# Attention in units of 512 queries of two heads instead of 1024

## The diff under test

A unit is 512 queries of both heads: 32 maxima over 1024 keys and 64 scores, where it was 64 and 128; there are 128 units instead of 64. A step takes two key tiles' scores of one head where it took two query halves of one key tile. A unit's output is 256 columns wide. Maxima run 12 steps ahead of their unit instead of 16. Exponentials are kept for 8 key tiles of 512 queries instead of 4 of 1024. In the last unit, and in the last 12 steps of the one before, a step scores both heads of one key tile. `RED`, the number of maxima of a unit, also sets how many the stage before finds for the first one. The steps of the next stage are woven into the last unit at other places, and the first reciprocals' stores are issued a unit earlier.

```diff
-QB = 512
-NQ = 2
-QU = NQ * QB
+QU = 512
 TI = QU // P
-CW = 2 * QB
+CW = 1024
 CQ = S // CW
 RED = 2 * TI * CQ
...
-    NX = 4
-    LAG = 2
-    QUAD = 2 * NQ
-    TILES = KT * QUAD
-    COPY_AT = 2 * QUAD
-    HQ = QB // 2
+    NX = 8
+    LAG = 4
+    TILES = 2 * KT
+    COPY_AT = 2 * LAG
+    HQ = QU // 2
...
-    AHEAD = 8
+    AHEAD = 12
...
+    def place(u, t):
+
+        if alone(u, t // 2):
+            return t // 2, 1 - t % 2
+        return t // 4 * 2 + t % 2, 1 - t // 2 % 2
...
-                for n in range(2 * AHEAD):
+                for n in range(AHEAD):
...
                     for j in range(start, end):
-                        for half in range(2):
-                            for g in range(NQ):
-                                if isinstance(u, int) and u == LAST:
-                                    score(QUAD * j + 2 * half + g, j, half, 1 - g, p, sb_, u)
-                                else:
-                                    find(j, 2 * half + g, p, sb_, u, more, loaded)
-                                    score(QUAD * j + 2 * half + g, j, g, 1 - half, p, sb_, u)
...
+                        for h in range(2):
+                            find(j, h, p, sb_, u, more, loaded)
+                            score(2 * j + h, p, sb_, u)
+                        if j < LAG:
+                            old = KT + j - LAG
+                            pe.wait_ge(s_e, u * TILES + (scored(u - 1, old) - TILES + E0))
+                            times_v(banks[FROM[sb_]], p if sb_ else 1 - p, old, False, j == LAG - 1)
+                        else:
+                            pe.wait_ge(s_e, u * TILES + (max(scored(u, j - LAG), COPY_AT if j == LAG else 0) + E0))
+                            times_v(banks[SUM[sb_]], p, j - LAG, j == LAG, False)
...
-                last_unit(4, 7)
+                last_unit(1, 6)
                 step.spread_out(pe, 0, 0, 0)
...
-                with loop(nc, ac, 0, NPAIR - 1) as k:
-                    for sb_ in range(SB):
-                        unit(k * SB + sb_, sb_)
+                with loop(nc, ac, 0, NPAIR * SB // LOOP - 1) as k:
+                    for sb_ in range(LOOP):
+                        unit(k * LOOP + sb_, sb_)
```

More of the change, by code:

```diff
@@ L126, in max_products @@
     for h in range(2):
-        last = pe.matmul(bank[:, h * QB:(h + 1) * QB], q[rows, base + i * P:base + (i + 1) * P],
-                         k[rows, c * CW + h * QB:c * CW + (h + 1) * QB], start=True, stop=True)
+        last = pe.matmul(bank[:, h * GT:(h + 1) * GT], q[rows, base + i * P:base + (i + 1) * P],
+                         k[rows, c * CW + h * GT:c * CW + (h + 1) * GT], start=True, stop=True)
     return last
@@ L865, in attend_phase, with alone, scored @@
     NS = 3
-    NX = 4
-    LAG = 2
-    QUAD = 2 * NQ
-    TILES = KT * QUAD
-    COPY_AT = 2 * QUAD
-    HQ = QB // 2
+    NX = 8
[3 more added lines that the diff above has]
+    HQ = QU // 2
     E0 = 8
-    STEPS = TI * CQ
-    AHEAD = 8
+    AHEAD = 12
     W = 32
     CH = 3
-    LOAD_AT, LOAD_GAP = 4, 8
-    END_OUT = (NPAIR * SB + 2) * QUAD * DMA
-    assert RED == 2 * STEPS and KT % NX == 0 and STEPS == KT and SB == 4 and PB == 8
+    LOAD_AT = 6
+    PIECES = 4
+    LAST = NPAIR * SB - 1
+    END_OUT = (NPAIR * SB + 2) * PIECES * DMA
+    assert RED == KT and KT % NX == 0 and NX == 2 * LAG and LAG % 2 == 0 and SB == 8 and PB == 8 and AHEAD % 2 == 0
+    def alone(u, j):
+        return isinstance(u, int) and (u == LAST or (u == LAST - 1 and j >= KT - AHEAD))
+    def place(u, t):
+        if alone(u, t // 2):
+            return t // 2, 1 - t % 2
+        return t // 4 * 2 + t % 2, 1 - t // 2 % 2
+    def scored(u, j):
+        return 2 * j + 2 if alone(u, j) else j // 2 * 4 + j % 2 + 3
     with ExitStack() as ctx:
@@ L889, in attend_phase @@
         V = [sb(f"v{p}", [P, 2, KT, W]) for p in range(NB)]
-        Ex = [sb(f"ex{j}", [P, QB]) for j in range(NX * QUAD)]
+        Ex = [[sb(f"ex{j}{w}", [P, QU]) for w in range(2)] for j in range(NX)]
         O = opening.o
@@ L894, in attend_phase @@
         nm = sb("nm", [P, TQ])
[L895 to L898, removed]
+        m2 = sb("m2", [P, BL], F32R)
+        m2T = sb("m2T", [P, BL])
+        s_all = ctx.enter_context(nc.psum_tensor(f"{name}_s", [P, NS * QU], F32))
+        ps = [s_all[:, k * QU:(k + 1) * QU] for k in range(NS)]
         pm = [ctx.enter_context(nc.psum_tensor(f"{name}_m{k}", [P, CW], F32)) for k in range(2)]
-        fourth = ctx.enter_context(nc.psum_tensor(f"{name}_po", [P, QB], F32))
+        fourth = ctx.enter_context(nc.psum_tensor(f"{name}_po", [P, QU], F32))
         banks = ps + [fourth[:, :]]
@@ L920, in attend_phase @@
         s_warm = sem("warm")
-        LAST = NPAIR * SB - 1
         step = back_steps(shared, ahead, late, [late.xh], [late.xl], [pm[0][:, 0:GT], pm[0][:, GT:2 * GT]],
@@ L961, in pair @@
                         u = k * SB + sb_
[L962 to L966, removed]
+                        if more and sb_ < 2 * len(TERMS):
+                            hold(sp, s_s, k * (SB * TILES) + (sb_ * TILES + LOAD_AT * 2 + 1), s_tick)
+                            load_term(sp, Q[1 - r], K[1 - r], s_ld[1 - r], parts, k + 1, sb_ % 2, sb_ // 2)
                             if sb_ == 0:
@@ L975, in pair @@
                         if not more and sb_ == 0:
-                            hold(sp, s_out, (2 + PB * SB) * (QUAD * DMA), s_tick)
+                            hold(sp, s_out, (2 + PB * SB) * (PIECES * DMA), s_tick)
                             fetch_ahead(sp, ahead, sources, constants)
+                        if not more and sb_ == SB - 2:
+                            fetch_reciprocals_ahead(sp, ahead, sources, late.s_tick)
                         if not more and sb_ == SB - 1:
-                            fetch_reciprocals_ahead(sp, ahead, sources, late.s_tick)
                             for g in range(2):
@@ L982, in pair @@
                         hold(sp, s_cp, u + 2, s_tick)
-                        for g in range(NQ):
+                        for g in range(2):
                             for w in range(2):
                                 t = W * (2 * g + w)
-                                sp.dma_start(out[:, bass.ds(head(k, w), 1), sb_ * QU + g * QB:sb_ * QU + (g + 1) * QB]
+                                sp.dma_start(out[:, bass.ds(head(k, w), 1), sb_ * QU + g * HQ:sb_ * QU + (g + 1) * HQ]
                                              .rearrange("d h s -> d (h s)"),
-                                             O[t:t + HD + 1, :]).then_inc(s_out, DMA)
+                                             O[t:t + HD + 1, 0:HQ]).then_inc(s_out, DMA)
                 pairs(sp, pair)
@@ L998, in _ @@
                     gp.memset(V[p][:, :, :, :], 0.0)
-                for j in range(LAG * QUAD):
-                    last = gp.memset(Ex[(NX - LAG) * QUAD + j][:, :], 1.0)
+                for j in range(NX - LAG, NX):
+                    for w in range(2):
+                        last = gp.memset(Ex[j][w][:, :], 1.0)
                 last.then_inc(s_one, 1)
@@ L1038, in _, with max_chunk, find, score @@
                 pe.sem_inc(s_s, 1)
-                def max_chunk(m, half, p, base, v):
-                    i, c, w = m // CQ, m % CQ, half // 2
-                    h = half % 2
+                def max_chunk(n, h, p, base, v):
+                    m, w = n // 2, n % 2
+                    i, c = m // CQ, m % CQ
                     if h == 0:
-                        pe.wait_ge(s_mr, v * RED + (2 * m + w + 1))
+                        pe.wait_ge(s_mr, v * RED + (n + 1))
                     rows = slice(HALF * w, HALF * w + ROWS)
-                    ins = pe.matmul(pm[w][:, h * QB:(h + 1) * QB],
+                    ins = pe.matmul(pm[w][:, h * GT:(h + 1) * GT],
                                     Q[p][rows, base + i * P:base + (i + 1) * P],
-                                    K[p][rows, c * CW + h * QB:c * CW + (h + 1) * QB], start=True, stop=True)
+                                    K[p][rows, c * CW + h * GT:c * CW + (h + 1) * GT], start=True, stop=True)
                     if h == 1:
                         ins.then_inc(s_m, 1)
-                def find(j, half, r, sb_, u, more, loaded):
-                    ahead = sb_ + 1 + (j + AHEAD) // STEPS
-                    m = (j + AHEAD) % STEPS
+                def find(j, h, r, sb_, u, more, loaded):
+                    ahead = sb_ + 1 + (j + AHEAD) // RED
+                    n = (j + AHEAD) % RED
                     if ahead >= SB and not more:
                         return
-                    if ahead == SB and m == 0 and half == 0:
+                    if ahead == SB and n == 0 and h == 0:
                         hold(pe, *loaded, s_tick)
-                    max_chunk(m, half, r if ahead < SB else 1 - r, ahead % SB * QU, u + (ahead - sb_))
-                def score(t, j, g, w, p, sb_, u):
```

(87 more changed lines are left out.)

## What the kernel has to compute

```python
q = apply_rope(proj(Wq, bq), cos, sin) * scale      # B=2, H=16, S=4096, 16 features a head
k = apply_rope(proj(Wk, bk), cos, sin)
attn = softmax(einsum('bhsd,bhtd->bhst', q, k), axis=-1)
out = einsum('bhst,bhtd->bhsd', attn, v)
```

## Baseline

| what | value |
|---|---|
| time, median of 3 (range) | 6239.24 us (6233.17 to 6242.59) |
| profiled execution, its span | 6246.42 us, 6244.6 us |
| TensorE, VectorE, ScalarE busy in the span | 99%, 95%, 78% |
| in 300 us of steady attention (from 3000) | 300.00, 298.77, 265.86 us |
| granted TensorE clock there | 1.00 |

### One profiled run, no edit

One profiled execution on the slowest core, in us unless ns is written; L12 is line 12 of the kernel. 1 busy time (PEld: TensorE's weight loads), 2 busy tenths in 40 slices (PEclk: granted clock), 3 DMA queues, 4 the chain that ended last, 5 costly groups with the idle time before them and its releaser, 6 DMA issues. The chain is left out here.

```text
span 6244.6 us, 157866 instructions
## 1 busy us (share of the span) xinstructions
PE 6174.1 (99%) x54388; PEld 2756.5 (44%) x54388; DVE 5915.9 (95%) x6787; ACT 4865.9 (78%) x8968; POOL 432.8 (7%) x619
## 2 busy tenths in 40 slices
PE   8999999999999999999999999999999999999999
PEld 6887333333333333333333333333333333333787
DVE  7998999999999999999999999999999999993787
ACT  4443488888888888888888888888888888887222
POOL 3443100000000000000000000000000000000332
PEclk9999699999999999999999999999999999999999
DMA  2335110101010101010101010101010101000111
GB/s 84 124 118 133 27 17 14 17 14 17 14 17 14 17 14 17 14 17 14 17 14 17 14 17 14 17 14 17 12 20 11 19 9 21 7 22 21 56 56 34
DMA packets 121565, 177.16 MB, mean 28 GB/s; under 512 B 62016, under 2 KB 78944, under 8 KB 117728
## 3 DMA queue, kind: packets, MB, share of 16 engines
q1 hardware_dynamic: 120928, 168.25, 11.8%
HBM read 98.47 MB, written 69.73 MB: 27 GB/s over the span
## 5 line engine op out<-in xcount | busy, mean ns | idle before, releaser
L1217 DVE TENSOR_REDUCE at_mx<-at_m 128x1 f32<-128x1024 f32 x4027 | 4927.3, 1224 | 31.7 <-PE at_m L1048 11.3
L1182 ACT ACTIVATE at_ex<-at_s 128x512 f32<-128x512 f32 x6144 | 3436.8, 595 | 473.2 <-PE at_s L1072 70.0
L1048 PE MATMUL at_m<-at_k,at_q 48*128 48x512 f32 x8032 | 2927.6, 444 | 0.0
L1072 PE MATMUL at_s<-at_q,at_k 50*128 50x512 f32 x6144 | 2398.3, 446 | 2.9 <-ACT at_ex L1182 2.7
L1082 PE MATMUL at_s<-at_ex,at_v 128*32 128x256 f32 x24576 | 1966.1, 392 | 0.0
L1048 PEld LDWEIGHTS at_m<-at_k,at_q 48*128 48x128 f32 x8032 | 1184.2, 185 | 1658.6 <-DVE at_mx L1217 1644.8
L1182 ACT ACTIVATE at_ex<-at_po 128x512 f32<-128x512 f32 x2048 | 1218.8, 595 | 146.7 <-PE at_po L1072 11.0
L1072 PEld LDWEIGHTS at_s<-at_q,at_k 50*128 50x128 f32 x6144 | 984.1, 185 | 37.8 <-ACT at_ex L1182 20.4
L1082 PEld LDWEIGHTS at_s<-at_ex,at_v 128*32 128x32 f32 x24576 | 483.6, 108 | 1113.2 <-issue 557.1
L1072 PE MATMUL at_po<-at_q,at_k 50*128 50x512 f32 x2048 | 908.1, 443 | 0.1
L1082 PE MATMUL at_po<-at_ex,at_v 128*32 128x256 f32 x8240 | 664.7, 395 | 0.0
(11 more groups left out here) (230 smaller groups left out, 3513.1 us busy)
## 6 DMA issues: line engine op xcount, KB each, us to landing
at_q<-q_parts SPq DMA_DIRECT2D x96, 256.0 KB, 5.0
at_k<-k_parts SPq DMA_DIRECT2D x96, 256.0 KB, 6.3
q_parts<-fr_parts SPq DMA_DIRECT2D x64, 256.0 KB, 2.2
k_parts<-fr_parts SPq DMA_DIRECT2D x64, 256.0 KB, 2.5
attended<-at_o SPq DMA_DIRECT2D x256, 34.0 KB
fr_x<-in_x SPq DMA_DIRECT2D x16, 512.0 KB, 4.3
after_ffn<-fr_acc SPq DMA_DIRECT2D x16, 512.0 KB, 3.0
v_by_head<-fr_v SPq DMA_DIRECT2D x16, 512.0 KB, 4.4
```

The lines of the kernel that those rows point to most:

```text
L1048: ins = pe.matmul(pm[w][:, h * QB:(h + 1) * QB], Q[p][rows, base + i * P:base + (i + 1) * P], K[p][rows, c * CW + h * QB:c * CW + (h + 1) ...
L1072: pe.matmul(banks[SCORE[sb_][t]], K[p][rows, j * P:(j + 1) * P], Q[p][rows, sb_ * QU + g * QB:sb_ * QU + (g + 1) * QB], start=True, stop=T ...
L1182: ac.activation(Ex[QUAD * (j % NX) + slot][:, :], banks[SCORE[sb_][t]], ACT.Exp)\
L1217: ve.tensor_reduce(out=mx[u][:, i, c:c + 1], in_=first[(RED + k) % len(first)][:, 0:CW] if opens else pm[w][:, :], op=ALU.max, axis=AX.X)\
```

## Measured

The edit saved 0.57% of the run time.

| | before | after |
|---|---|---|
| time, median of 5 (range) | 6239.18 us (6232.05 to 6242.59) | 6200.25 us (6197.97 to 6207.86) |
| profiled execution, its span | 6246.42 us, 6244.6 us | 6197.97 us, 6196.1 us |

The ratio is 0.9943, with a 95% interval of 0.9931 to 0.9954: about 36 us less by the ratio, 39 by the medians. The two profiled executions lie 48 us apart, because that of before is slower than its median and that of after faster.

The account below looks back on a forecast made before the run. The prediction took TensorE, 99% busy at full clock, to set the 1.230 us step, so only the two ends change: -36 - 4.5 + 44 - 40 + 6 = about -31 us, giving 6208 us, range 6192 to 6232.

Parts of the forecast that it names:

- The step of steady attention stays at 1.230 us, since TensorE sets it and VectorE has 0.1 us to spare: Steady attention: the period of a step stays 1.230 us, as TensorE is 99% busy and VectorE's maxima can follow after 1.13 us.
- Twice as many unit boundaries cost nothing: Unit boundaries in attention: 64 more chains of four small VectorE operations cost nothing, as four steps around them keep the pace.
- The strongest case against the forecast: Unit boundaries: 64 added ones each cost about 0.75 us, 48 us come back, time 6256 us; no chance of its own given.
- 32 maxima fewer alone at the end of the front, -36 us, and four fewer in the opening, -4.5 us: Before the first scores: 32 fewer maxima at 1.13 us, -36 us; opening takes 12 maxima ahead instead of 16, -4.5 us.
- 36 more steps with a maximum, +44 us: Steady attention: the 36 maxima taken from front and opening move into steady steps at 1.23 us each, +44 us.
- From the last maximum to the last copy 36 steps fewer, -40 us, and 6 us more of exposed waits: End of attention: 12 + 32 steps without maxima instead of 16 + 64, at 1.1 us, -40 us; exposed waits +6 us.
- two exponentials set this price: Steps without maxima at the end of attention: each was priced at 1.1 us, the time of two exponentials.
- the +6 us: End of attention: the woven-in next stage, about 30 us, stays, but its chain has less cover; +6 us for exposed waits.

## Looking back

### Why the prediction was right, and where a term was off

The main cause: 36 maxima that VectorE formed alone, before any score could be formed (32 at the end of the stage before attention, the front, and 4 as attention opens), now run beside scores. A unit's maxima must be known before its scores, so those of the first unit that stand alone are pure waiting; 45 did before the change, and with half the unit 13 do. In the traces that took 36.2 us off the end of the front and 5.3 us off the opening of attention, 41.4 us in all, of a measured gain of 36 to 39 us (ratio 0.9943, 0.9931 to 0.9954; 6239.2 to 6200.3 us). It was shown from both sides. With the 32 front maxima put back into the changed kernel the time was 6246.1 us, nothing gained over the kernel before (6239.8 us beside it). With half of them left out of the old kernel, whose units stay at 1024 queries, it was 32 us shorter than the old kernel (21 to 42). The other stages nearly cancel: 47.2 us more from the first score to the last maximum, 47.0 less from there to the last output copy. They do so only because the change also issues one set of stores earlier, which is worth 13 us (below).

Step by step:

- "The step of steady attention stays at 1.230 us, since TensorE sets it and VectorE has 0.1 us to spare": right. Before, 64 steps took 78.72 us; after, 32 take 39.36. Maxima alone follow each other after 1.13 us, and where steps without a maximum were scored as the others, six of them still took 7.37 us, 1.228 each, so the maximum does not set the step. The Trainium skill ("TensorEngine Tiling (Array Packing)", Key Properties) says that different tiles of the array can load weights and multiply in parallel. The changed kernel's trace agrees for a maximum's product and a score of the other head, which start together at 5599.11 and 5599.12 us and take 0.49 us each.
- "Twice as many unit boundaries cost nothing": right. The strongest case against the forecast was that each of the 64 added boundaries would cost its small VectorE operations, 48 us. With four more small operations in every unit the unit still took 39.36 us and the kernel 6204.8 us.
- "32 maxima fewer alone at the end of the front, -36 us, and four fewer in the opening, -4.5 us": right, -36.2 and -5.3.
- "36 more steps with a maximum, +44 us": measured +47.2. 44.3 is 36 x 1.230. The opening has two steps fewer at half clock, which takes back 2 us, and 1 us is not accounted for. Two new waits add 3.6 us: VectorE idles 1.4 us at 5081 and 2.2 us at 5605, the second behind 2.6 us in which ScalarE issues nothing. With ScalarE's loop unrolled further that wait was absent and the time the same, so it isn't what the result hangs on.
- "From the last maximum to the last copy 36 steps fewer, -40 us, and 6 us more of exposed waits": the direction was right, and this term was mis-sized. It came to -47.0 us (120.4 to 73.4). The steps gave 42, not 40: the 16 steps without maxima before the old last unit still took 1.230 us, those of the old last unit 1.117, so 91 us before and 44 x 1.117 = 49 after; that two exponentials set this price, as I had it, was not shown. The rest, the next stage's work woven in, went from 29 to 24 us where I had added 6. The failed step is the +6 us: it left out that the change also issues the stores of the first reciprocals earlier. In the old order TensorE waited for them even with the long last unit, 1.73 us, and then had half its clock to 5700 us; the kernel before has

```profile
5692.11 0.50 PE L1409 MATMUL at_m<-bk_rec,bk_spread 32*128 32x512 f32 x1 [1.73 <-DMA bk_rec<-reciprocals]
```

With the old order put back into the changed kernel the wait was 10.24 us and this stage 13.5 us longer, and the kernel took 6217.3 us. The rest was then 38 us, 9 more than before the change: a shorter cover did expose waits in the old order of the stores, and the new order took them away.

The sum was -31 us and the measurement -36 to -39, inside the range. That it came so close is in part luck: the end was forecast 13 us too dear and the steps with maxima 3 us too cheap, and the two errors partly cancel. The balance shows why the forecast held although its largest terms nearly cancel. Both kernels have 4096 steps with scores. 36 more of them with a maximum cost 44.3 us, and the steps without one, 80 before and 44 after, give back 42.1, so moving the 36 maxima costs 2 us, while each had cost 1.13 us alone.

Open: with the front's maxima put back the kernel lost 43 to 46 us where the front shows 36.2. In that trace the surplus lies where the edit does nothing, and more than half of it in one late unit (45.9 us instead of 41.5) that took 47.6 to 48.9 us in the traces of three runs with other edits; so it need not belong to this edit, but that was not tested. Why the rest of the last stage went from 29 to 24 us was not taken apart further: the stores alone are worth more than that, and the other places of the next stage's steps were not tried by themselves.

### What to carry to other kernels

In a pipeline whose first unit must be prepared before anything can overlap, price the prologue by what runs alone in it: here 1.13 us a maximum, against at most 0.11 us (1.230 - 1.117) for one that rides beside scores. Smaller units shortened both ends here, and their added boundaries were free because the engine that pays for them has slack in each step; read that slack as the pace of the operation alone against its pace in the loop. When the last unit shrinks, check first what the next stage waits for behind it: one reordered store was worth 13 us there.

### What the runs showed of the hardware

A step without its maximum is not cheaper by itself. If its two scores are of one head, and so use the same row half of the array, it still takes 1.23 us (7.37 us for six steps, in the run that scored them as the others); if they are of both heads, 1.117 us (6.70 us for six, in the changed kernel). What sets the 1.117 was not tested; in those 6.70 us ScalarE stood for only some 0.5 us.

TensorE's clock made the profiled executions differ by more than some of the terms. The opening of attention, at a granted clock of 0.50, ran at 2.16 us a step for 9 steps in the changed kernel and for 11 in the kernel before. A short wait could bring the half clock back in the middle of attention: with the reciprocals' stores put back TensorE waited 1.82 us for an exponential before 5605.76 us, and the windows (length, busy us of TensorE and of the others, then the granted clock) show

```profile
5595.00:5600.00 5.00, 5.00 (x52) 1.82 (x48) 4.98 (x5) 4.55 (x10) 0.00 (x0) 1.00 0.02 5
...
5605.00:5610.00 5.00, 4.24 (x23) 1.53 (x25) 1.43 (x2) 3.16 (x6) 0.00 (x0) 0.56 0.02 5
5610.00:5615.00 5.00, 5.00 (x28) 1.55 (x26) 2.45 (x2) 2.35 (x5) 0.00 (x0) 0.50 0.00 0
...
5625.00:5630.00 5.00, 5.00 (x52) 1.82 (x48) 4.99 (x7) 4.42 (x10) 0.00 (x0) 1.00 0.01 3
```

that is 1.2 instead of 2.4 GHz for some 17 us. The unit took 48.9 us instead of 39.4. In the changed kernel's trace the same wait, 1.69 us long, left the clock at 1.00, and the unit took 41.5 us. So one wait of under 2 us cost about 2 us in one trace and 9 to 10 in another. Three more traces with this wait (the front's maxima put back, the small operations doubled, the pairing left out) all fell to half clock behind it, and the unit took 45.9, 47.6 and 48.7 us. The kernel before has no such wait from 5480 to 5640 us; it comes with the change, and with ScalarE's loop over 8 units it was absent.
